# A mixture-of-experts stage written as one straight program, with its router ahead of the first expert and the next layer's values behind the last

## What was changed

`experts_prepare`, `experts` and `alibi_prepare` become one block without loops. The 33 pairs are 11 turns of 3 pairs x 4 batches, the shared expert among the last; `w_hi` and `w_lo` are held twice, so that a turn's weights are split during the turn before. Normalising, transposing and routing go by batches of four tiles; TensorE transposes and routes all four batches before the first gates and ups, and turns the weights of batches 1 to 3 behind units 1, 3 and 4. VectorE chooses for batches 0 and 1 ahead of the units and for 2 and 3 among units 0 to 2. The sigmoid of the shared gate is made from Exp. The second normalisation's statistics follow each batch's last add, its scaling is divided between VectorE and GpSimd, and values come from whole batches. The attention's weights are loaded in this block; the biases are made at the start of `alibi_attention`. In `latent`, x of batches 1 to 3 and the weights `w_uv` and `w_o` are loaded later, some memsets move (the clearing ones on GpSimd ahead of everything, VectorE's behind the normalising), and the table for Sqrt is loaded early; `WARM` is 0, so its matmuls are none.

```diff
 latent: sync
                 load_x(0)
                 sp.dma_start(w_uq[:, :, :], ...).then_inc(uqk_loaded, 16)
+                sp.wait_ge(side_made, 1)
                 for b in range(1, B):
                     load_x(b)
 latent: tensor
+                pe.wait_ge(zero_set, 2)
                 pe.wait_ge(made, 2)
+                for _ in range(WARM):
+                    pe.matmul(banks[0], ident[:, :], zeros[:, 0:S], start=True, stop=True)
 latent: scalar
-                act.dma_start(w_uv[:, :, :], ...).then_inc(uvo_loaded, 16)
-                act.dma_start(w_o[:, :, :], ...).then_inc(uvo_loaded, 16)
...
+                act.activation(warm[:, :], eps[:, :], ACT.Sqrt)
                 deviations(0, 1, 0)
                 act.wait_ge(small_loaded, 16 * 7)
-                for i in range(KEYBIAS):
+                for i in (TURN0, TURN1):
+                    prepare(0, i, banks[2 + i])
+                act.dma_start(w_uv[:, :, :], ...).then_inc(uvo_loaded, 16)
+                act.dma_start(w_o[:, :, :], ...).then_inc(uvo_loaded, 16)
+                for i in range(LATENT, KEYBIAS):
                     prepare(0, i, banks[2 + i])
 experts (new)
+        PR = 3
+        TURNS = (E0 // 2 + 1) // PR
+        GROUP = PR * B
+        UNITS = TURNS * GROUP
 experts: sync
+                for n in range(UNITS):
+                    g, b, p = place(n)
+                    if g == 0 and p == 0:
+                        sp.wait_ge(combT_done, b + 1)
+                        sp.dma_start(comb_dram[:, tokens(b)], combT[:, b % 2, :]).then_inc(stored, 16)
+                        sp.wait_ge(stored, 16 * (b + 1))
+                    load_weight(n)
+                    s = g * PR + n % GROUP
+                    if n % GROUP < PR and g + 1 < TURNS:
+                        sp.wait_ge(w_split, s + 1)
+                        load_weights(s + PR)
 experts: tensor
+                turn(0)
+                route(0)
+                turn(1)
+                route(1)
+                turn(2)
+                route(2)
+                turn(3)
+                turn_comb(0)
+                route(3)
+                for n in range(UNITS):
+                    gates_ups(n)
+                    if n in (1, 3, 4):
+                        turn_comb((1, 3, 4).index(n) + 1)
+                    if n >= 2:
+                        down(n - 2)
+                down(UNITS - 2)
+                down(UNITS - 1)
+                turn_again(0)
+                turn_again(1)
+                values(0)
+                turn_again(2)
+                values(1)
+                turn_again(3)
+                values(2)
+                values(3)
 experts: scalar
+                act.activation(warm[:, :], eps[:, :], ACT.Sqrt)
+                root(0, 0, 1)
+                copy_turned(0)
+                root(0, 1, B)
+                split(0)
+                copy_turned(1)
+                exps(0)
+                copy_turned(2)
+                split(1)
+                exps(1)
+                copy_comb(0)
+                copy_turned(3)
+                split(2)
+                for n in range(UNITS):
+                    g, k = divmod(n, GROUP)
+                    silu(n)
+                    if n > 0:
+                        high(n - 1)
+                    if n == 2:
+                        exps(2)
+                        exps(3)
+                    if n in (1, 3, 4):
+                        copy_comb((1, 3, 4).index(n) + 1)
+                    if g + 1 < TURNS and k in (5, 7, 9):
+                        split((g + 1) * PR + (k - 5) // 2)
 experts: gpsimd
+                high_x(0)
+                low_x(0)
+                split(0)
+                high_x(1)
+                low_x(1)
+                split(1)
+                split(2)
+                high_x(2)
+                low_x(2)
+                high_x(3)
+                low_x(3)
+                for n in range(UNITS):
+                    g, k = divmod(n, GROUP)
+                    scale(n)
+                    if g + 1 < TURNS and k in (5, 7, 9):
+                        split((g + 1) * PR + (k - 5) // 2)
+                normalise_again(1)
+                normalise_again(3)
 experts: vector
+                statistics(0, 0, stats_done, meanvar_done)
+                invert(0, 0, 1, 1)
+                dve.wait_ge(rstd_done, 1)
+                normalise(0)
+                for b in range(1, B):
+                    statistics(0, b, stats_done, meanvar_done)
+                invert(0, 1, B, 2)
+                dve.wait_ge(rstd_done, 2)
+                normalise(1)
+                take_logits(0)
+                choose(0)
+                normalise(2)
+                weigh(0)
+                take_logits(1)
+                choose(1)
+                normalise(3)
+                weigh(1)
+                take_logits(2)
+                take_logits(3)
+                for n in range(UNITS):
+                    hide(n)
+                    if n > 0:
+                        low(n - 1)
+                    if n < 2:
+                        choose(n + 2)
+                    if n == 2:
+                        weigh(2)
+                        weigh(3)
+                    if n % PR == 2 and PR + 2 <= n < UNITS - 1:
+                        add(n - PR)
+                    if n in (UNITS - GROUP + PR + 2, UNITS - GROUP + 2 * PR + 2):
+                        statistics(1, (n - (UNITS - GROUP)) // PR - 1, stats3_done, meanvar3_done)
+                low(UNITS - 1)
+                invert(1, 0, 2, 1)
+                dve.wait_ge(rstd3_done, 1)
+                normalise_again(0)
+                add(UNITS - 1 - PR)
+                statistics(1, 2, stats3_done, meanvar3_done)
+                add(UNITS - 1)
+                statistics(1, 3, stats3_done, meanvar3_done)
+                invert(1, 2, B, 2)
+                dve.wait_ge(rstd3_done, 2)
+                normalise_again(2)
+                for b in range(B):
+                    copy_values(b)
 alibi_attention: vector, ahead of the first queries
+                dve.wait_ge(far, 3)
+                for h in range(H1):
+                    dve.tensor_scalar(biases[:, h, :], distance[:, :], float(slopes[h]), None, ALU.mult).then_inc(biased, 1)
```

More of the change, by code:

```diff
@@ L1006, in _, with experts @@
                 tiles(dve, add)
-def experts_prepare(nc, x, ident, eps, banks, xT_hi, xT_lo, comb_dram, ins):
+def experts(nc, x, ident, eps, psum, banks, comb_dram, xT1, v_all, w_out1, w_qk, lo_rows, ins):
     with ExitStack() as ctx:
[L1013 to L1016, removed]
-        EA = E0 + 2
[L1018 to L1109, removed]
-                    m.then_inc(norm.used, 1)
-                ahead(pe, lambda t, u: norm.tensor_turn(pe, t, u), route, RING, 3)
-                pe.wait_ge(comb_done, 1)
-                pe.wait_ge(exp_done, 2)
-                for t in range(NT):
-                    m = pe.transpose(banks[4 + t // 4][0:EA, (t % 4) * P:(t % 4 + 1) * P], comb[:, t, :], ident[:, :])
-                    if t % 4 == 3:
-                        m.then_inc(comb_turned, 1)
@@ L1145, in experts @@
+        hidden_hi, hidden_lo = sb("hidden_hi", [P, 4, S], F32R), sb("hidden_lo", [P, 4, S], F32R)
+        ps_g, ps_u = banks[0:2], banks[2:4]
+        pair_of_banks = [psum[:, i * 1024:(i + 1) * 1024] for i in range(4)]
+        ps_o = pair_of_banks[2:4]
+        turn_banks, again_banks = [2, 3, 2, 3], [0, 1, 2, 3]
+        comb_banks = [5, 7, 6, 7]
+        router_loaded, values_loaded, out_loaded = sem("router_loaded"), sem("values_loaded"), sem("out_loaded")
         w_loaded = [sem(f"w_loaded{p}") for p in range(PR)]
@@ L1147, in experts @@
+        exp_done, comb_done, comb_turned, combT_done = (
+            sem(n) for n in ("exp_done", "comb_done", "comb_turned", "combT_done"))
         w_hi_done, w_split = sem("w_hi_done"), sem("w_split")
@@ L1151, in experts, with place, tokens, batch_tiles @@
         down_done, added = sem("down_done"), sem("added")
-        def unit(g, k):
-            return B + g * UNITS + k
-        def split(g, p):
-            return 1 + g * PR + p
-        def loads(g, p):
-            return 32 * g + (64 if p == PR - 1 else 32)
-        def splits_in_turn(g, last, split_pair):
-            def at(k):
-                if k < 2:
-                    split_pair(g, k + 2, unit(g, k) - 2)
-                elif k >= UNITS - 2 and not last:
-                    split_pair(g + 1, k - (UNITS - 2), unit(g, k) - 2)
-            return at
+        meanvar3_done, stats3_done, std3_done, rstd3_done = (
+            sem(n) for n in ("meanvar3_done", "stats3_done", "std3_done", "rstd3_done"))
+        xn3_dve, xn3_pool, turned3, xT1_done, valued, v_out = (
+            sem(n) for n in ("xn3_dve", "xn3_pool", "turned3", "xT1_done", "valued", "v_out"))
+        def place(n):
+            g, k = divmod(n, GROUP)
+            return g, k // PR, k % PR
+        def tokens(b):
+            return slice(b * S, (b + 1) * S)
```

(143 more changed lines are left out.)

409 lines of the change are left out of this document (200 added, 209 removed).

## The program it belongs to

```python
h = layernorm(x)                                   # 2048 tokens x 256
shared = sigmoid(h @ shared_expert_gate_w.T) * ((silu(h @ shared_gate_w.T) * (h @ shared_up_w.T)) @ shared_down_w.T)
top_vals, top_idx = top_k(softmax(h @ router_w.T), 8)
comb = scatter(top_vals / sum(top_vals))           # 2048 x 64
for e in range(64):                                # all experts, all tokens
    g, u = split(h @ gate_up_proj[e].T, 2)
    out += ((silu(g) * u) @ down_proj[e].T) * comb[:, e]
x = x + out + shared
h = layernorm(x)
q, k, v = split(h @ W_qkv, 3)                      # then softmax(q k / 4 + alibi + causal) v, W_o
```

## Baseline

| what | us |
|---|---|
| time, median of 3 runs (lowest to highest) | 2091.2 (2088.36 to 2096.91) |
| the profiled execution's own time | 2097.46 |
| its span | 2095.7 |
| TensorE busy, in the span | 1773.2 (85%) |
| VectorE, ScalarE, GpSimd busy | 1106.8, 890.1, 739.5 |
| mean granted TensorE clock | 0.912 of full |

### Its profile

The page is one execution under the profiler, slowest core; times in us unless marked ns, Lnnn a source line. Parts: engine busy times, 40 slices in busy tenths (PEclk is TensorE's granted clock), DMA queues, the critical chain, the costliest instruction groups (busy, mean ns, idle before and its releaser), DMA issues. The chain is left out here.

```text
span 2095.7 us, 35185 instructions
## 1 busy us (share of the span) xinstructions
PE 1773.2 (85%) x11482; PEld 1465.7 (70%) x11482; DVE 1106.8 (53%) x2699; ACT 890.1 (42%) x1885; POOL 739.5 (35%) x670
## 2 busy tenths in 40 slices
PE   4799999999995499999999997668888863299998
PEld 2678788788884378888888886435545553199998
DVE  2676677677774334444443444346666743155453
ACT  2666676667671223323332332146656631022231
POOL 2444545445543234434443442100000012445454
PEclk9899999999996599999999999579998985599999
DMA  5200000000000222223312311000000010423331
GB/s 136 103 1 2 1 2 1 1 2 2 1 2 2 78 84 84 70 90 90 91 63 91 90 60 40 0 21 3 1 1 2 0 41 22 171 73 111 98 93 21
DMA packets 86887, 96.72 MB, mean 46 GB/s; under 512 B 17695, under 2 KB 65184, under 8 KB 86688
## 3 DMA queue, kind: packets, MB, share of 16 engines
q1 hardware_dynamic: 72413, 83.26, 12.7%
q0 software_dynamic: 7296, 8.47, 2.0%
q10 hardware_dynamic: 7044, 3.43, 0.7%
HBM read 78.43 MB, written 17.47 MB: 46 GB/s over the span
## 5 line engine op out<-in xcount | busy, mean ns | idle before, releaser
L405 POOL TENSOR_TENSOR l_probs<-l_probs,l_inverses 128x512 f32<-128x512 f32 x256 | 260.7, 1040 | 296.4 <-DVE l_inverses L879 296.4
L1327 POOL TENSOR_TENSOR scaled<-gate,weight 128x512 f32<-128x512 f32 x132 | 170.8, 1294 | 328.7 <-ACT gate L1281 328.7
L1360 DVE TENSOR_TENSOR hidden<-psum,scaled 128x512 f32<-128x512 f32 x132 | 91.3, 692 | 345.7 <-POOL scaled L1327 345.7
L1281 ACT ACTIVATE gate<-psum 128x512 f32<-128x512 f32 x132 | 78.8, 597 | 380.4 <-PE psum L1227 380.4
L866 DVE TENSOR_REDUCE l_neg_max<-psum 128x2 f32<-128x1024 f32 x128 | 156.4, 1223 | 83.7 <-PE psum L565 83.2
L1227 PE MATMUL psum<-xT_hi,w_hi 128*128 128x512 f32 x528 | 165.7, 395 | 13.5 <-POOL w_lo L1334 13.4
L725 ACT ACTIVATE l_probs<-psum,l_neg_max 128x512 f32<-128x512 f32 x256 | 175.1, 698 | 0.6 <-DVE l_neg_max L866 0.6
L734 ACT CAST l_probsT_hi<-psum 128x512 fp32r<-128x512 f32 x256 | 139.3, 596 | 78.4 <-PE psum L573 78.2
L872 DVE TENSOR_TENSOR l_probsT_lo<-psum,l_probsT_hi 128x512 fp32r<-128x512 f32 x256 | 163.7, 675 | 11.4 <-ACT l_probsT_hi L734 11.3
L1240 PE MATMUL psum<-w_hi,hidden_hi 128*128 128x256 f32 x528 | 152.0, 288 | 17.2 <-DVE hidden_lo L1365 14.0
L1227 PE MATMUL psum<-xT_lo,w_hi 128*128 128x512 f32 x528 | 164.1, 392 | 0.0
(11 more groups left out here) (275 smaller groups left out, 4275.1 us busy)
## 6 DMA issues: line engine op xcount, KB each, us to landing
weight<-comb_dram SPq DMA_DIRECT2D x264, 128.0 KB, 2.9
w<-in_w SPq DMA_DIRECT2D x16, 1024.0 KB, 5.7
w_raw<-in_w_gu SPq DMA_DIRECT2D x33, 256.0 KB, 3.0
dispatched_dram<-l_UT SPq DMA_DIRECT2D x8, 650.0 KB, 6.4
rows<-dispatched_dram SPq DMA_DIRECT2D x8, 650.0 KB, 8.7
w_raw<-in_w_d SPq DMA_DIRECT2D x33, 128.0 KB, 3.1
x<-in_hidden SPq DMA_DIRECT2D x4, 512.0 KB, 11.0
l_w_o<-in_w_o ACTq DMA_DIRECT2D x1, 2048.0 KB, 16.3
```

Source lines behind the costliest of these rows:

```text
L405: pool.tensor_tensor(probs[:, q, :], probs[:, q, :], inverses[:, k % 4, i:i + 1].to_broadcast([P, S]), ALU.mult).then_inc(scaled, 1)
L1327: pool.tensor_tensor(scaled[:, u, :], gate[:, u, :], weight[:, buffer, :], ALU.mult).then_inc(scaled_done, 1)
```

## A guess before measuring

The prediction took TensorE to bound the units (520 of 530 us busy), with gains in its waits for VectorE around them: 42 + 25 + 10 + 8 = 85 us saved, giving 2006 us, between 1975 and 2040.

## Measured

New time over old: 0.9583, so faster.

The kernel with the change takes 2004.3 us in the median of 4 runs (2003.11 to 2007.31), beside 2089.78 us of the kernel before: a ratio of 0.9583, with a 95% interval from 0.9559 to 0.9606. Its profiled execution took 2004.46 us, with a span of 2002.7 us, 93.0 us less than the span of the profile before; that execution of the kernel before was one of its longer ones.

The account below looks back on a forecast made before the run.

Parts of the forecast that it names:

- The router: Way to the first gates and ups: some 103 us of preparation becomes an estimated 55 us; about 42 us saved.
- The values: Between last down and first queries: 75 us becomes an estimated 50, with a load coming early; 25 us saved.
- The loops: In the units: 17 waits for the hidden low part cost 14 us; without turns' ends 10 us come back.
- The start: First transposes wait 20.2 us for x behind other loads; smaller traffic ahead should give 8 us back.
- The other side: In the 132 units: straight program, adds and extra choosing cost 0.8 us each, 106 us, about 2112 us; slower: 0.03.

## Looking back

### Why the prediction was right in sum and wrong in several of its terms

The forecast was 2006 us, the kernel takes 2004.3 (0.9583 of the time before, 0.9559 to 0.9606). The main cause is the one that was forecast: TensorE no longer stands waiting between the stages. The 132 units themselves, which are over a quarter of the span, did not become faster. The two ways around them did: from the end of the first attention to the first gates 76.5 us became 32.4, and from the last down to the first queries 71.5 became 27.4. The start gave another 10.8 us.

- **The router, forecast 42 us less, measured 44.1.** The difference came out; the two ends that it was taken from did not. The forecast read 103 us of preparation in the 120 us from 640 to 760 us, leaving 17 us for the first four units, and set 55 us against it, which makes 48 and not 42. From the end of the first attention to the first gates the traces have 76.5 us before the change and 32.4 after it (37 with the late choosing, which the 55 included). The first gates came at 720.2 us, so 40 us of those 120 belonged to units: the first four took 25.3 us, and more followed. (The 4.1 us for a unit were a slip, too: 24 matmuls at 5.6 per us are 4.3 us.) Both ends were too high, by some 26 and 18 us, and that they largely cancelled is luck. The gain itself needs a division. With all choosing, all stores and the wait for them put back ahead of the units, the way to the first gates took 49.1 us instead of 32.4 and the units 4.8 us less. So hiding the choosing is worth 12 us net, and some 32 us come from working on four tiles at a time, choosing for the first batches beside the routing, having no block's end, and having the first weights split beforehand; these were not divided further. The low clock that was allowed for was there (0.56 granted in the stretch).
- **The values, forecast 25 us less, measured 37.4 up to the first turned probabilities.** This term was sized too small, because it priced TensorE's own work at the low level of the clock, at 26.8 us. With the statistics of the first batches behind the last units, and scaling and transposing by batches, TensorE kept working, the granted clock was 0.92 in the stretch, and the 64 matmuls took 16.1 us. With the values put back into a block of their own, tile by tile, the granted clock fell to 0.50, the matmuls took 26.8 us again, 22.8 us of waits for normalised tiles came back, and the stretch grew by 33.0 us. Which part of the new ending keeps the clock up was not divided. The load that now comes early and the biases that moved out are the remaining 11.1 us, by subtraction. The biases were priced at 5 us; the stretch behind the first queries grew by 6.7 us: VectorE makes all sixteen ahead of the first low queries, 7.8 us in its timeline, and TensorE waits 6.5 us.

```profile
1276.27 7.81 DVE L1810 TENSOR_SCALAR biases<-distance 128x512 f32<-128x512 f32 x16 [3.14 <-POOL distance L1613]
1284.01 0.68 DVE L1768 SCALAR_TENSOR_TENSOR q_lo<-psum,q_hi 128x512 fp32r<-128x512 f32 x1
```

- **The loops, forecast 10 us less, measured 2.6 us more for the units.** This step failed. It read 14.0 us of waits for the hidden low part, 17 times, as the cost of the turns' ends. With the loops of the kernel before written out and nothing else changed, the same 14.0 us in 17 waits stayed and the time was 0.9996 of before (0.9971 to 1.0022). In the trace 16 of the 17 (12.0 us) follow a low product of VectorE that ran beside GpSimd's subtraction of the next weights' high part: it takes 0.68 us alone and 1.7 to 2.2 us beside it. (No run took that split away, so this cause is argued from the durations.) The last wait, 1.9 us, is that of the last unit, in both kernels. The change put the splits elsewhere, and the listed waits fell to 7.7 us, but little time was won by it: in the 110 units behind the first twenty, the units held up by a split lost 12.7 us before and lose 12.0 us now, more of them and less each. Two things cost time. The choosing of batches 2 and 3 among the first units costs 4.8 us, so that the first twenty units gained only 1.7 us. And the transposed inputs came to lie on a multiple of 256 bytes, where the twelve gates and ups of a unit take 2.56 us instead of 2.52; over 132 units that is 5 us, and the 110 units took 476.9 us instead of 472.5. Moving the inputs by 160 bytes, with the weights' place within 256 bytes unchanged, brought the old pace back (472.9 us) and took 4.2 us off the units; moving those of the kernel before onto a multiple slowed its units by 6.4 us.
- **The start, forecast 8 us less, measured 10.8.** The size came near for another reason than the forecast's, which had the first transposes wait for x behind other loads. VectorE began to read the first batch of x at 5.5 us before the change and at 5.1 us after it. What came late was ScalarE: it issued the loads of two weights of the attention until 17.4 us, and the square root that normalising needs came at 18.8 us, with VectorE waiting 11.9 us for it. With those loads issued behind it, the square root came at 6.9 us and the first transposes began at 9.4 us instead of 20.2. With the old start put back whole, the 10.8 us returned, and nothing behind it made up for them; what each of its edits is worth was not divided.
- **The other side: a unit 0.8 us dearer.** It didn't come. A unit's cost rose by 0.02 us on average (2.6 us over 132).

So the sum came out by luck: two errors of about 12 us each cancelled, the loops' 10 us that never were against the values' clock. (The four measured terms add up to 89.7 us, beside 85.5 us between the medians: they are read from one execution of each kernel, and that of the kernel before took 7.7 us more than its median.)

The Trainium skill states, in "SBUF — State Buffer", section "SBUF: two separate sides", that VectorE and GpSimd share a pair of ports as a lock that one instruction holds to its end, and that a VectorE operation with two inputs in SBUF takes part in that against a GpSimd operation that reads SBUF. The trace agrees: the low product reads two tiles in SBUF, and the one that started at 696.82 us, while GpSimd's split held from 696.13 to 697.98 us, ended at 698.53 us, 0.55 us behind the split, as did all 30 of them.

### What to carry to other kernels

Read where a stretch's idle time comes from before giving it a cause: 12 of 14 us of waits that seemed to lie at a loop's end go with another engine's instruction that ran at the same time, and the way to see it is to compare the durations of one operation, long ones with short ones, and to ask what ran beside the long ones. Check a fall of listed waits by the starts of equal units of work: here 4.2 us less of them in 110 units won 0.7 us. When a tile comes late, follow the wait to the engine that it names: here x had long arrived, and ScalarE was still issuing loads. Stages that only prepare are worth joining to their neighbours where TensorE waits in them, and price what is left at both levels of the clock, since keeping TensorE busy may keep its clock. When tiles move in memory, compare the pace of unchanged matmuls before and after; a pad of a few words can be worth some microseconds.

### What the runs showed of the hardware

- The place of the moving operand in its partition changes the pace of the 128x512 float32r matmuls. At 160 bytes past a multiple of 256 the twelve of a unit took 2.52 us from first start to last, with 227 ns from start to start in the second half; on a multiple they took 2.56 us, with 231 to 238 ns. The weights lay at 160 past one in both. It was turned on and off in two kernels, at a granted clock of 1.00; the places are those of the tiles' layout.
- The Trainium skill gives 215.7 ns from start to start for 512 columns at the full clock in "TensorE: Matmul & The Clock Gate", section "Part 1: The HAM clock gate". Here no group was as quick: some 227 ns was the best, so the measurement decides for these operands.
- A low product of VectorE, 0.68 us alone, took 1.71 us each of the 30 times that a subtraction of GpSimd ran beside it in the kernel after, and up to 2.18 us in the kernel before.
- Seven turns of hardware loops on five engines, against the same program written out, made no difference that shows: 579.9 and 579.3 us for the units.
- ScalarE issued two loads of weights from 5.33 to 17.43 us in the kernel before, and its first computation came behind them, at 17.51 us; with those two loads issued later it came at 5.32 us.
